# Cross attention with the quarters interleaved on TensorE, and the keys copied out of PSUM by VectorE

### Which function is being tuned?

```python
# layer 0: query = layernorm(x), key = value = ctx
Q = proj(query, w_q, b_q); K = proj(key, w_k, b_k); V = proj(value, w_v, b_v)
scores = einsum('bhqd,bhkd->bhqk', Q, K) / sqrt(d_k)
attn = softmax(scores, axis=-1)
out = einsum('bhqk,bhkd->bhqd', attn, V)
x = x + einsum('bsd,ed->bse', out, w_o) + b_o
# layer 1: the same, but with a mask
scores = scores + mask * -1000000000.0
```

### Which lines change?

On TensorE the four quarters of the score product are issued together, with the quarter as the inner loop, behind all the waits that the quarters had one by one. The transposes of the next block's tokens, which stood between quarter 0 and quarter 1, now follow all four. The product with the values is interleaved in the same way, behind the waits for all four transposed quarters. The keys are copied from PSUM by VectorE, in two instructions of 128x256 (add the bias, multiply by `parity`), in place of four of 128x128 on ScalarE.

```diff
-            def scores(b, u, q):
-                if q == 0:
-                    pe.wait_ge(q_ready, b + 1)
-                    pe.wait_ge(k_ready, b + 1)
-                elif q == 1:
-                    pe.wait_ge(v_ready, b + 1)
-                elif q == 2 and not (isinstance(b, int) and b < 2):
+            def scores(b, u):
+                pe.wait_ge(q_ready, b + 1)
+                pe.wait_ge(k_ready, b + 1)
+                pe.wait_ge(v_ready, b + 1)
+                if not (isinstance(b, int) and b < 2):
                     pe.wait_ge(x_added, b - 1)
-                elif not (isinstance(b, int) and b < 1):
-                    pe.wait_ge(s_read, (b - 1) * NQ + q + 1)
+                if not (isinstance(b, int) and b < 1):
+                    pe.wait_ge(s_read, (b - 1) * NQ + NQ)
                 for c in range(KC):
-                    ins = nc.tensor.matmul(psS[:, q, ...
-                ins.then_inc(s_done, 1)
+                    for q in range(NQ):
+                        ins = nc.tensor.matmul(psS[:, q, ...
+                        if c == KC - 1:
+                            ins.then_inc(s_done, 1)
...
-            def heads(b, u, q):
-                pe.wait_ge((pT_even, pT_odd)[q % 2], b * 2 + q // 2 + 1)
+            def heads(b, u):
+                pe.wait_ge(pT_even, b * 2 + 2)
+                pe.wait_ge(pT_odd, b * 2 + 2)
                 for c in range(KC):
                     for e in range(2):
-                        ins = nc.tensor.matmul(psA_h[32 * q:32 * q + 32, c, :], ...
+                        for q in range(NQ):
+                            ins = nc.tensor.matmul(psA_h[32 * q:32 * q + 32, c, :], ...
...
                 if has_cur(i):
-                    scores(i, par, 0)
+                    scores(i, par)
                 if has_next(i):
                     turn_tokens(i + 1, 1 - par)
-                if has_cur(i):
-                    for q in range(1, NQ):
-                        scores(i, par, q)
...
-            def copy_k(b, u, c):
-                act.wait_ge(k_done, b + 1)
-                for e in range(2):
-
-                    ins = nc.scalar.activation(kT[u][:, c, e, :], psK[:, c, :], ACT.Identity, bias=bk[:, c, e:e + 1], scale=parity[:, e:e + 1])
-                if c == KC - 1:
-                    ins.then_inc(k_ready, 1)
...
-                if has_next(i):
-                    copy_k(i + 1, 1 - par, 0)
                 if has_prev(i):
                     copy_oT(i - 1, 1 - par)
                 if has_next(i):
-                    copy_k(i + 1, 1 - par, 1)
                     copy_q(i + 1, 1 - par)
                 if has_cur(i):
                     exponentials(i, par, 3)
...
+            def copy_k(b, u):
+                dve.wait_ge(k_done, b + 1)
+                for c in range(KC):
+                    ins = nc.vector.scalar_tensor_tensor(out=kT[u][:, c, :, :], in0=psK[:, c, None, :].to_broadcast([P, 2, T]), scalar=xb[:, 1, c:c + 1],
+                                                         in1=parity[:, :, None].to_broadcast([P, 2, T]), op0=ALU.add, op1=ALU.mult)
+                ins.then_inc(k_ready, 1)
...
                 if not isinstance(i, int) or i + 2 < NB:
                     normalise(i + 2, par)
                 if has_next(i):
+                    copy_k(i + 1, 1 - par)
                     copy_v(i + 1, 1 - par)
                 if has_prev(i):
                     add_output(i - 1, 1 - par)
```

More of the change, by code:

```diff
@@ L67, in cross_attention @@
         oT = [sb(f"oT{u}", [P, KC, T]) for u in range(2)]
-        bk = sb("bk", [P, KC, 2])
         sums = [sb(f"sums{u}", [P, 2]) for u in range(2)]
@@ L166, in values @@
                 ins.then_inc(v_done, 1)
-            def scores(b, u, q):
-                if q == 0:
-                    pe.wait_ge(q_ready, b + 1)
-                    pe.wait_ge(k_ready, b + 1)
-                elif q == 1:
-                    pe.wait_ge(v_ready, b + 1)
-                elif q == 2 and not (isinstance(b, int) and b < 2):
+            def scores(b, u):
[3 more added lines that the diff above has]
+                if not (isinstance(b, int) and b < 2):
                     pe.wait_ge(x_added, b - 1)
-                elif not (isinstance(b, int) and b < 1):
-                    pe.wait_ge(s_read, (b - 1) * NQ + q + 1)
+                if not (isinstance(b, int) and b < 1):
+                    pe.wait_ge(s_read, (b - 1) * NQ + NQ)
                 for c in range(KC):
-                    ins = nc.tensor.matmul(psS[:, q, c * 2 * T:(c + 1) * 2 * T], qT[u][32 * q:32 * q + 32, c, :],
-                                           kT[u][32 * q:32 * q + 32, c, :, :], start=True, stop=True,
-                                           tile_position=(32 * q, 0))
-                ins.then_inc(s_done, 1)
+                    for q in range(NQ):
+                        ins = nc.tensor.matmul(psS[:, q, c * 2 * T:(c + 1) * 2 * T], qT[u][32 * q:32 * q + 32, c, :],
+                                               kT[u][32 * q:32 * q + 32, c, :, :], start=True, stop=True,
+                                               tile_position=(32 * q, 0))
+                        if c == KC - 1:
+                            ins.then_inc(s_done, 1)
             def turn(b, u, q):
@@ L190, in turn @@
                 ins.then_inc(p_turned, 1)
-            def heads(b, u, q):
-                pe.wait_ge((pT_even, pT_odd)[q % 2], b * 2 + q // 2 + 1)
+            def heads(b, u):
+                pe.wait_ge(pT_even, b * 2 + 2)
+                pe.wait_ge(pT_odd, b * 2 + 2)
                 for c in range(KC):
                     for e in range(2):
[L196 to L199, removed]
+                        for q in range(NQ):
+                            ins = nc.tensor.matmul(psA_h[32 * q:32 * q + 32, c, :], vv[u][:, NQ * c + q, e, :], pT[q][:, 2 * c + e, :],
+                                                   start=(e == 0), stop=(e == 1), tile_position=(0, 32 * q))
+                ins.then_inc(h_done, 1)
             def output(b, u):
@@ L229, in step @@
                 if has_prev(i):
-                    for q in range(NQ):
-                        heads(i - 1, 1 - par, q)
+                    heads(i - 1, 1 - par)
                 if has_next(i):
@@ L302, in _ @@
             copy_xT(0, 0)
-            act.wait_ge(biases_set, 1 + 2 * KC)
-            for c in range(KC):
-                copy_k(0, 0, c)
+            act.wait_ge(biases_set, 1)
             copy_q(0, 0)
@@ L456, in _ @@
             nc.vector.tensor_scalar(xb[:, 0, :], xb[:, 0, :], XSCALE, None, ALU.mult).then_inc(biases_set, 1)
-            for c in range(KC):
-                for e in range(2):
-                    nc.vector.tensor_tensor(bk[:, c, e:e + 1], xb[:, 1, c:c + 1], parity[:, e:e + 1], ALU.mult).then_inc(biases_set, 1)
             normalise(0, 0)
@@ L462, in _ @@
             dve.wait_ge(zeroed, 1)
+            copy_k(0, 0)
             copy_v(0, 0)
```

### Where does the old version spend its time?

The page is one execution under the profiler, slowest core; times in us unless marked ns, Lnnn a source line. Parts: engine busy times, 40 slices in busy tenths (PEclk is TensorE's granted clock), DMA queues, the critical chain, the costliest instruction groups (busy, mean ns, idle before and its releaser), DMA issues. The chain is left out here.

```text
span 3452.6 us, 69573 instructions
## 1 busy us (share of the span) xinstructions
PE 3049.9 (88%) x18532; PEld 2585.8 (75%) x18532; DVE 2267.1 (66%) x6386; ACT 1474.9 (43%) x5204; POOL 1521.4 (44%) x1920
## 2 busy tenths in 40 slices
PE   5899755999999999999999999986888877999980
PEld 4777644888888888888888888865777677999980
DVE  4555487777777777777777777775777665554534
ACT  4878631333333333333333333325888613333320
POOL 3544454333444333444333444333444405665657
PEclk9999956999999999999999999998999958999995
DMA  2000031111122211122111122111000013222214
GB/s 81 11 11 12 8 122 51 68 68 68 67 77 81 68 67 67 67 80 78 67 67 67 68 86 72 67 64 41 11 11 11 14 41 95 75 80 74 80 42 144
DMA packets 113897, 209.74 MB, mean 61 GB/s; under 512 B 10690, under 2 KB 41668, under 8 KB 113220
## 3 DMA queue, kind: packets, MB, share of 16 engines
q1 hardware_dynamic: 106244, 188.56, 16.0%
q0 software_dynamic: 6912, 18.88, 2.0%
q10 hardware_dynamic: 576, 0.53, 0.1%
HBM read 142.91 MB, written 27.27 MB: 49 GB/s over the span
## 5 line engine op out<-in xcount | busy, mean ns | idle before, releaser
L1004 DVE SCALAR_TENSOR_TENSOR X<-ea_psE,ea_gn,X 128x256 f32 x1536 | 613.5, 475 | 73.3 <-PE ea_psE L1073 45.8
L986 DVE SCALAR_TENSOR_TENSOR raw<-ea_psE,ea_gv,raw 128x128 f32<-128x128 f32 x1536 | 441.5, 343 | 71.4 <-PE ea_psE L1045 70.2
L319 POOL TENSOR_TENSOR x_pr<-x_pr,x_rr 128x512 f32<-128x512 f32 x256 | 276.4, 1083 | 406.7 <-DVE x_rr L382 403.8
L924 POOL TENSOR_TENSOR raw<-raw 128x128 f32<-128x128 f32 x256 | 118.1, 461 | 669.7 <-DVE raw L986 669.7
L1045 PE MATMUL ea_psE<-ea_W,xs 128*128 128x512 f32 x1536 | 407.7, 405 | 0.0
L1045 PE MATMUL ea_psE<-W,xs 128*128 128x512 f32 x1536 | 407.6, 405 | 0.0
L1073 PE MATMUL ea_psE<-W,ea_cs 128*128 128x512 f32 x1536 | 379.8, 400 | 0.0
L1073 PE MATMUL ea_psE<-ea_W,ea_cs 128*128 128x512 f32 x1536 | 379.8, 400 | 0.0
L910 ACT ACTIVATE raw<-ea_psE,ea_gn 128x256 f32<-128x256 f32 x512 | 201.0, 475 | 332.3 <-PE ea_psE L1073 332.3
L1073 PEld LDWEIGHTS ea_psE<-W,ea_cs 128*128 128x128 f32 x1536 | 281.0, 188 | 64.2
L1073 PEld LDWEIGHTS ea_psE<-ea_W,ea_cs 128*128 128x128 f32 x1536 | 281.0, 188 | 64.2
(11 more groups left out here) (185 smaller groups left out, 5915.8 us busy)
## 6 DMA issues: line engine op xcount, KB each, us to landing
xs<-xs_dram SPq DMA_DIRECT2D x66, 1024.0 KB, 5.8
ea_stage<-in_hw SPq DMA_DIRECT2D x64, 288.0 KB, 5.5
ea_W<-ea_split SPq DMA_DIRECT2D x64, 288.0 KB, 2.5
W<-ea_split SPq DMA_DIRECT2D x64, 288.0 KB, 2.6
ff_stage<-in_fw SPq DMA_DIRECT2D x32, 512.0 KB, 4.1
y_dram<-ff_yr SPq DMA_DIRECT2D x40, 256.0 KB
x_cT<-in_ctxT SPq DMA_DIRECT2D x64, 128.0 KB, 2.1
xs_dram<-ei_xs SPq DMA_DIRECT2D x32, 256.0 KB, 2.0
```

Of the source, the lines that this page charges most:

```text
L319: nc.gpsimd.tensor_tensor(pr[u][:, q], pr[u][:, q], rr[u][:, q, :, None].to_broadcast([P, HQ, T]), ALU.mult).then_inc(pn_ready, 1)
L986: ins = nc.vector.scalar_tensor_tensor(out=acc, in0=src, scalar=w, in1=acc, op0=ALU.mult, op1=ALU.add)
L1004: nc.vector.scalar_tensor_tensor(out=xb, in0=src, scalar=gn[:, b, 2 * j + e:2 * j + e + 1], in1=xb, op0=ALU.mult, op1=ALU.add).then_inc(ad ...
```

### How long did it take before?

| | |
|---|---|
| median of 3 runs | 3450.81 us (3449.37 to 3452.25) |
| span of the profiled execution, first to last instruction | 3452.6 us |
| TensorE busy (weight loads counted apart) | 3049.9 us, 88% |
| VectorE busy | 2267.1 us, 66% |
| ScalarE busy | 1474.9 us, 43% |
| GpSimd busy | 1521.4 us, 44% |
| keys copied by ScalarE, L260 | 256 instructions, 36.5 to 2730.2 us, median 452 ns |
| stretch 200 to 300 us (layer 0): TensorE, VectorE, ScalarE, GpSimd busy | 90.70, 52.59, 81.18, 48.25 us of 100 |
| stretch 2550 to 2600 us (layer 1): the same | 44.90, 35.63, 40.45, 22.98 us of 50 |

### What was expected?

No engine alone was taken to bound the cross attention loop, but a critical path across TensorE, ScalarE and VectorE. Terms of +0.1 and +0.9 us a step over 31 steps per layer gave 3482 us; predicted 3481, range 3445 to 3510.

### Did it help?

The edit cost 0.81% of the run time.

The changed kernel took 3479.48 us in the median of 4 runs (3478.69 to 3481.86), the kernel before 3451.19 us. The ratio is 1.0081, with a 95% interval of 1.0067 to 1.0095: slower by 0.8%, 28 us. The forecast was 3481 us.

The account below looks back on a forecast made before the run.

Parts of the forecast that it names:

- The wait for the addition: Cross attention, both layers: quarter 0 of the scores now waits for the output's addition and starts 0.75 us later per step.
- the scores in one piece: Score product in cross attention: issuing all quarters together perhaps gains 0.1 us a step; counted in both layers' sums.
- Removed from this path is ScalarE's second pair of key copies, 0.8 us: Cross attention's critical path: moving these copies to idle VectorE removes 0.8 us, a gain the new wait cuts off.
- I take 1.9 us, a gain of 0.55: Product with the values, both layers: interleaving its 32 instructions shortens it from 2.46 to 1.9 us per step.
- the strongest way to a faster kernel: Product with the values takes 1.1 us, both layers gain another 0.8 us a step, about 3432 us; faster: chance 0.17.
- The late start in layer 1, 0.7 us: Layer 1's product with the values must wait for ScalarE's last transposed quarter, 0.7 us later per step; layer 0 no delay.
- +3 in layer 0 and +28 in layer 1: Cross attention totals over 31 steps each, from +0.1 us a step in layer 0 and +0.9 in layer 1.

### Why the forecast's number held and some of its steps did not

The changed kernel took 3479.5 us, 28 us more than before; the forecast was 3481 us. The main cause of the slowdown is the merging of the score quarters. Put back alone in the changed kernel, the old scores took it from 3479.5 to 3399.0 us. Merged, all four quarters wait for the addition of an earlier block's output, where the first quarter ran beside it. The cost has two parts. TensorE idles 0.82 us a step on that wait, and the scores start 0.9 us later, which is 44 us in all (3399.0 to 3443.3 us, the latter with matmuls of no use added in TensorE's idle times, which held its clock up). And without these the granted clock falls to the lower level again and again, 15 times in layer 0 and 20 times in layer 1: another 36 us (3443.3 to 3479.5). Against these 80 us stand 59 us from interleaving the product with the values, taken alone (3450.3 to 3391.3 us); the copy of the keys, added to that, costs 8 (3391.3 to 3399.0 us). The four add up to +29 us because each kernel of this chain differs from the last by one edit; that is no check of its own. No run separates the merged waits from the new place of the token transposes; that it is the wait is read from the trace.

**The wait for the addition: right, a little small.** The forecast had the scores start 0.75 us later against the end of the product with the values. They start 0.90 us later in both layers (2.75 us behind that end, where it was 1.85), after 0.82 us of idle time. Of this the scores in one piece gave 0.27 us back in layer 0 (7.57 to 7.30 us from their start to the next product), forecast as 0.1, and nothing in layer 1. So at full clock the merging made the step 0.61 us longer in layer 0 (10.51 to 11.12) and 0.9 us in layer 1 (11.63 to 12.52).

**"Removed from this path is ScalarE's second pair of key copies, 0.8 us": wrong.** The forecast put these copies on the critical path. With the copy moved to VectorE and nothing else changed, no step in the middle of a layer became shorter by more than a hundredth of a microsecond, and the kernel took 3460.5 us, 10 more than before. The queries were ready 0.9 us before quarter 0 of the scores began; it stood behind the output projection in TensorE's own order. Of two things that end at the same time I took the one that the waits named, and not the engine that was busy until then. The sum took no gain from it, since the wait cut it off, so the error did no harm.

**"I take 1.9 us, a gain of 0.55": mis-sized, the step that failed.** This is the product with the values, 2.46 us before. Interleaved it took 1.08 us, a gain of 1.38. The forecast had named about that, 1.1 us, as the strongest way to a faster kernel. The spacing of 68 ns between weight loads, from which the 1.9 us were taken, was that of loads mostly into the same columns as their forerunner; interleaved over four column quarters, 32 loads took 0.84 us, 26 ns each. The Trainium skill (TensorE: Matmul & The Clock Gate, section Part 3: Packing small matmuls) gives a measured speedup of 2.38 times for three column tiles at once. The trace shows a gain of that size for other shapes and another order to compare with: four quarters took 1.08 us, 2.3 times less than one quarter after the other.

**The late start in layer 1, 0.7 us: right.** The merged product has to wait for ScalarE's last transposed quarter. With the product alone changed, layer 0 gained the full 1.38 us a step and layer 1 only 0.56, so the late start cost 0.82; TensorE idled 0.73 us for that quarter.

**The clock: missed.** The forecast put no term for it; it was 1.00 in both layers before. Its rival case, a product of 1.1 us, was put at 3432 us in all; the drops, 36 us, and the stalls below are what that sum lacked. A step of layer 0 with a drop took 12.69 us and one without 11.11; in layer 1 it was 13.3 and 12.5. In a step of layer 0 that fell, TensorE had idled for 0.82 and 2.05 us between bursts of work, in one that did not for 0.82 and 1.96; with added matmuls the idle times were 0.4 and 1.15 us and no step of the middle fell. The Trainium skill (TensorE: Matmul & The Clock Gate, section A second HAM failure mode: psum-queue depth-cycling) tells of a kernel in which short idle times between groups of matmuls made the clock swing; the trace here agrees, with idle times of 2.05 us and less.

**The expert attention, 11 us: missed.** Nothing of its text was changed. Twelve unrelated VectorE instructions ahead of the block loop of the kernel before gave it 8.5 us more (3461.3 us in all), with the same stall of VectorE, 0.95 to 1.6 us, in 15 of its 32 double passes as in the changed kernel, and none in the kernel before. In both kernels these are just the double passes with two to four transfers of the kind "instruction" ahead of the stalled instruction, which starts 1.25 to 1.53 us after the last of them has landed; in the kernel before the last lands within 0.3 us of it and nothing stalls. The Trainium skill (Runtime: NRT & Kernel Launch, section Instruction fetch mechanics) says that instructions come in blocks and that a taken branch out of the loaded part forces a fetch. A loop that comes to lie otherwise against such blocks would fit these transfers, but that it is VectorE's own instructions that come late is not shown, and stays open.

So the forecast came to +31 us by +3 in layer 0 and +28 in layer 1. Measured were -3 and +25, and 11 in a stage that it did not look at. The gain that it had made too small, 0.83 us a step or some 51 us over 62 steps, was nearly cancelled by 36 us of clock drops and 11 us of stalls. The closeness is luck, and so is the direction. With the measured terms in place of the forecast ones, the forecast's own sum is 0.90 - 1.38 - 0.27 = -0.75 us a step in layer 0 and 0.90 + 0.82 - 1.38 = +0.34 us in layer 1, some 13 us less in all. With the clock held up the changed kernel did take less than the one before, 3443.3 against 3450.3 us. The new wait, which the forecast named as the cost, is real, but it made the kernel slower only together with the clock drops.

### What carries over to other kernels?

Merging several small pieces of TensorE work into one makes all of them wait for the latest of their operands, here at 0.9 us a step: keep the piece that can start early in front, as the old scores did, and interleave where all operands are ready, as in the product with the values. When a change takes busy time from TensorE in a loop that other engines pace, read the granted clock by stretches of a few microseconds; some idle-time matmuls are a cheap test of what its drops cost, here 36 us. When a stage changes whose text did not, compare the lengths of its passes and the instruction counts ahead of it, and look for instruction transfers beside its stalls, before looking for a cause in its data.

### What did the runs show of the hardware?

- Four column quarters of 128x32 weights, interleaved: 32 instructions in 1.08 us, against 2.46 us quarter by quarter. Four row quarters of 32x128 gained less: 12 instructions for three quarters took 1.15 us in their old order, 16 for four 1.15 us interleaved.
- The granted clock fell to the lower level in about every second step of layer 0, after idle times of TensorE of 0.82 and 2.05 us (the steps between had 0.82 and 1.96); with them cut to 0.4 and 1.15 us by added matmuls it stayed at 1.00. A drop cost 1.6 us in layer 0 and 0.8 in layer 1.
- Twelve instructions more in VectorE's program moved a later, unchanged stage from 1725.3 to 1733.8 us; in the four kernels that had another twelve there it was 1734.9 to 1736.3. In all five, VectorE stalled in the 15 of 32 double passes with two to four instruction transfers ahead of one of its instructions, and went on 1.25 to 1.53 us after the last had landed.
